# Moving the choice of experts on VectorE from a pair's last slot to the next pair's first slot

### What does this kernel compute?

```python
x = x + tanh(g_xattn) * xattn(layernorm(x), ctx, ctx)      # 16 heads of 16, D = 256
xf = layernorm(x)
logits = xf @ Wg                                           # 2048 tokens x 16 experts
_, topi = jax.lax.top_k(logits, 2)
gates = softmax(where(mask(topi), logits, -inf))
for e in range(16):
    h = silu(xf @ W1[e] + b1[e]) * (xf @ W11[e] + b11[e])
    y = y + (h @ W2[e] + b2[e]) * gates[:, e, None]
z = silu(xf @ Ws1 + bs1) * (xf @ Ws11 + bs11) @ Ws2 + bs2
x = x + tanh(g_ffn) * (y + z)
```

### Which lines change?

`choose(j - 1)` no longer follows `choose_copy(j - 1)` in the last slot of pair j. It is called one pair later, as `choose(j - 2)` in the first slot, behind that slot's row maxima and reciprocal and ahead of the statistics of the second layer norm. In the last pair the choice for the pair before stays in the last slot. The choices for pairs 0 to 5 move; the instructions of a choice are the same.

```diff
                     if not behind and u == 0:
                         copy_xnT(j + 1)
+                    if behind and u == 0 and not (isinstance(j, int) and j < 2):
+                        choose(j - 2)
 
                     if behind and u < 2:
                         ln2_stats(j - 1, u)
...
                     if behind and u == 3:
                         choose_copy(j - 1)
-                        choose(j - 1)
+                        if isinstance(j, int) and j == LAST:
+                            choose(j - 1)
```

### What did one profiled run look like?

One profiled execution on the slowest core, in us unless ns is written; L12 is line 12 of the kernel. 1 busy time (PEld: TensorE's weight loads), 2 busy tenths in 40 slices (PEclk: granted clock), 3 DMA queues, 4 the chain that ended last, 5 costly groups with the idle time before them and its releaser, 6 DMA issues.

```text
span 591.1 us, 11866 instructions
## 1 busy us (share of the span) xinstructions
PE 554.5 (94%) x3212; PEld 441.8 (75%) x3213; DVE 361.8 (61%) x860; ACT 226.5 (38%) x760; POOL 337.0 (57%) x278
## 2 busy tenths in 40 slices
PE   5889999999977999978999999999999999999995
PEld 4556666666656888756888888888888888888884
DVE  5658888888765652224566655555666555445685
ACT  1797787688695211111222222212222222232331
POOL 5587899999775256660445745474454550236660
PEclk9999999999998999989999999999999999999999
DMA  7571001001111153243255877558557210113324
GB/s 276 238 302 50 12 27 37 18 18 35 27 74 26 74 175 137 98 151 121 86 205 206 273 279 256 194 187 296 185 184 268 80 52 20 33 58 89 87 75 143
DMA packets 32321, 76.07 MB, mean 129 GB/s; under 512 B 4896, under 2 KB 21408, under 8 KB 29344
## 3 DMA queue, kind: packets, MB, share of 16 engines
q1 hardware_dynamic: 12944, 51.52, 24.1%
q10 hardware_dynamic: 16272, 15.74, 8.3%
q0 software_dynamic: 3072, 8.39, 4.4%
HBM read 54.93 MB, written 18.61 MB: 124 GB/s over the span
## 4 chain that ended last, share of the span: by engine, by line
PE 69%; POOL 12%; issue 7%; another core or an unknown queue 4%; DVE 3%; ACT 3%; POOLq 1%; ACTq 0%; DVEq 0%
PE mid L678 14%; PE big L659 7%; PE big L661 7%; PE big L660 7%; POOL arena L1358 5%; PE big L580 4%; PE big L578 4%; PE big L579 4%; PE mid L669 3%; ACT arena L764 2%; POOL arena L1344 2%; PE work L427 2%; PE work L643 2%; PE last L597 2%
## 5 line engine op out<-in xcount | busy, mean ns | idle before, releaser
L833 ACT ACTIVATE last<-arena 128x512 f32<-128x512 f32 x47 | 28.3, 602 | 185.7 <-DVE arena L1236 185.7
L764 ACT ACTIVATE arena<-big,nmax 128x128 f32<-128x128 f32 x256 | 90.0, 388 | 12.4 <-DVE nmax L949 12.3
L678 PE MATMUL mid<-dring,arena 128*128 x376 | 88.9, 379 | 0.0
L1236 DVE TENSOR_TENSOR arena<-big,bring 128x512 f32<-128x512 f32 x47 | 32.5, 692 | 90.3 <-PE big L661 90.3
L659 PE MATMUL big<-u_hi,xsT_hi 128*128 x188 | 82.9, 441 | 1.7 <-issue 1.7
L661 PE MATMUL big<-u_hi,xsT_lo 128*128 x188 | 74.4, 396 | 0.0
L1358 POOL TENSOR_TENSOR arena<-arena,rinv 128x1024 f32<-128x1024 f32 x32 | 60.7, 1897 | 23.6 <-DVE rinv L957 23.6
L1374 POOL TENSOR_TENSOR u_lo<-arena,u_hi 128x2048 fp32r<-128x2048 f32 x16 | 73.3, 4584 | 1.3
L660 PE MATMUL big<-u_lo,xsT_hi 128*128 x188 | 73.8, 392 | 0.0
L678 PEld LDWEIGHTS mid<-dring,arena 128*128 128x128 f32 x376 | 67.8, 190 | 7.4
L1452 POOL TENSOR_TENSOR pool_mark<-mhalf 128x1 f32<-128x1 f32 x15 | 2.9, 193 | 108.2 <-PE big L661 91.3
(11 more groups left out here) (162 smaller groups left out, 1162.0 us busy)
## 6 DMA issues: line engine op xcount, KB each, us to landing
arena<-up_w_dram SPq DMA_DIRECT2D x16, 1024.0 KB, 7.6
bring<-expert_bias_dram SPq DMA_DIRECT2D x16, 640.0 KB, 5.3
dring<-down_w_dram SPq DMA_DIRECT2D x18, 512.0 KB, 3.3
sorted_y<-arena ACTq DMA_DIRECT2D x47, 128.0 KB, 1.8
arena<-sorted_x ACTq DMA_DIRECT2D x43, 128.0 KB, 2.1
sorted_x<-dring SPq DMA_DIRECT2D x3, 1536.0 KB, 8.6
dring<-up_w_dram SPq DMA_DIRECT2D x2, 1024.0 KB, 4.7
xf_all<-xfs SPq DMA_DIRECT2D x16, 128.0 KB, 2.0
```

The costliest lines, as they stand in the source:

```text
L678: i = mm(mid[:, 1, 0:D], gT[:, p, c, :], dring[:, slot, c * D:(c + 1) * D], start=(c == 0), stop=(c == HC - 1))
L764: i = nc.scalar.activation(probs[:, u % 2, h, :], big[:, u % 2, h // 4, (h % 4) * CTX:(h % 4 + 1) * CTX], ACT.Exp, bias=nmax[:, u % 2, h:h ...
```

### What were the times without the change?

| profiled execution | |
|---|---|
| its time | 593.29 us |
| its span in the trace | 591.1 us |
| PE (TensorE) busy | 554.5 us, 94% |
| DVE (VectorE) busy | 361.8 us, 61% |
| POOL (GpSimd) busy | 337.0 us, 57% |
| ACT (ScalarE) busy | 226.5 us, 38% |
| chain that ended last, shares | PE 69%, POOL 12%, issue 7%, DVE 3%, ACT 3% |
| 100 to 125 us, busy of 25 us | PE 23.91, DVE 21.23, ACT 19.50, POOL 22.48 |

### Did it help?

The kernel now needs 1.6% more time.

The changed kernel takes 602.17 us (median of 10 runs, 596.86 to 606.66), and the kernel before 591.9 us beside it (10 runs): a ratio of 1.0157 with a 95% interval of 1.0111 to 1.0203. It is slower by 1.6%. The medians differ by 10.3 us, and the means by 9.3 us without two executions of the changed kernel in a slower state (606.15 and 606.66 us), which the ratio leaves out. The profiled execution took 599.07 us, with a span of 597.3 us.

The account below looks back on a forecast made before the run. It took the attention stage as the bound, with GpSimd nearly always busy and waiting only for VectorE's reciprocal. 594 us plus 6 to 9 for six moved choices, less some slack, gave about 600.5 us, range 593.5 to 606.

Parts of the forecast that it names:

- only part of the time given up at the pair's end is won: VectorE at the pair's end: row maxima start at about 104.7 instead of 106.13 us, gaining only 1.4 of 3.6 us.
- the copy of the keys, and behind it the second addition of attention, come later: VectorE, first slot: key copy ends at 111.0 to 112.8 against 109.89 us; second addition starts 1.0 to 2.7 us later.
- its own terms: VectorE from about 106.1 us: choice 2.2 to 4 us, two statistics 0.8 us each, copy of the keys 0.88 us.
- GpSimd then waits longer for the reciprocals in the second slot: GpSimd, second slot: its 0.38 us wait for VectorE's reciprocal grows, as that comes behind the later second addition.
- The choice's length: VectorE, first slot: the moved choice takes 2.2 to 4 us, as GpSimd runs long operations back to back there.
- The step that missed: Whole kernel: six moved choices at 1 to 1.5 us each add 6 to 9 us to 594, less some slack.
- some slack: Pairs outside the loop may absorb part of the 6 to 9 us; no size of its own given.
- TensorE's product at 1.13 us: TensorE, attention: the output product waits for the copy of the keys, then takes 1.13 us before the second addition.
- The way to the other side: VectorE: choice takes 1.5 us in a former wait, earlier maxima save GpSimd about 0.5 us a pair: 591 us; no chance given.

### Why was the prediction right, and the step in which it missed?

**The cause.** The choice (the two largest logits of each token, their indices and marks) now stands on VectorE ahead of the copy of the next pair's keys out of PSUM. TensorE, which works in program order, waits for that copy before its second output product of the attention, since the product goes into the buffer in which the keys lie. In the four pairs of the loop this wait was 1.48 to 2.88 us; before, the product had no such wait. The next addition, the row maxima and the reciprocals that GpSimd waits for stand behind that product. With the choice moved to just behind the copy of the keys, still in the first slot, the kernel took 586.52 us against 587.02 of the kernel before (ratio 1.0001, 0.9970 to 1.0031); with it just ahead of that copy, 598.32 us (1.0176, 1.0122 to 1.0229).

**What was forecast and came.** The prediction was slower, 600.5 us in a range of 593.5 to 606; the time was 602.17 us, ratio 1.0157 (1.0111 to 1.0203). Of its steps these came, the second in its size only with the clock's help:
- That only part of the time given up at the pair's end is won, since the row maxima must wait for the scores: in one pair they start 2.6 us after the logits are copied, as forecast, against 4.0 before. ScalarE's wait for them fell from 12.3 to 5.9 us, but its wait for transposed probabilities grew from 23.0 to 37.9 us.
- That the copy of the keys, and behind it the second addition of attention, come later, the addition by 1.0 to 2.7 us. In the same pair the addition came 11.05 us after the logits against 9.16, so 1.9 us later, but 0.94 us of that is a product slowed by the clock (2.07 us instead of 1.13). The copy of the keys ended 8.7 us after the logits, against 7.8 before; the forecast end, 111.0 to 112.8 us, is 8.9 to 10.7 by that count, and its own terms add up to 0.2 us less. Where the clock held behind a wait of about 1.5 us, the addition was 0.9 to 1.1 us later than in the same pair before: the late copy alone gives the low end.
- That GpSimd then waits longer for the reciprocals in the second slot: 2.52 us in one pair, against 0.38 in a pair before.

**The choice's length** was put at 2.2 to 4 us, with GpSimd's long operations holding it up. In the loop it took 2.3 us in one pair (110.65 to 112.94) and 3.3 us in another, where its one-hot compare alone took 1.70 us beside a normalisation. Moved behind the copy of the keys, where GpSimd runs one-column operations, the whole choice took 1.5 us. So the term was right, in the lower half of its bounds for the usual pair. The Trainium skill ("SBUF — State Buffer", section "Who interferes with whom") says that a VectorE instruction with two SBUF inputs contends with a GpSimd instruction that reads SBUF, and that the later one fully blocks. The traces agree for GpSimd's long operations: the compare took 0.84 and 1.70 us and ended 0.08 to 0.09 us after the operation that it met. They differ for its one-column operations: moved behind the copy of the keys, the compare took 0.23 us (88.84 to 89.07 us) inside one of 0.55 us (88.56 to 89.11 us), which did not hold it up.

**The step that missed** is the sum: six moved choices at 1 to 1.5 us each, less some slack, put at 6.4 us on a kernel of 594.09 us. Only the four pairs of the loop (pairs 2 to 5) lost time, 9.26 us together in the profile, or 2.3 us each; pairs 6 and 7 lost none there. Pair 7 took 19.19 us in that profile and 20.75 in a second one, against 19.59 before, with the clock at 0.50 for part of it in all three. In pair 6 the second addition came 9.3 us after the logits were copied both before and after, because there it is the inverse deviation from GpSimd that it waits for. The number of pairs was too high and the price of one too low, so the two errors pull against each other. What they left, 6.4 us against the measured 9.3, was partly hidden by the starting time: the kernel before took 591.9 us over ten runs, 2.2 us less than the three runs from which the forecast set out. That 600.5 came so near to 602.17 us is therefore in part luck.

**Why one cost more.** The forecast took TensorE's product at 1.13 us, its length at full clock. Where it did stay at 1.00, a pair took 22.57 us against 21.44, which is 1.1 us and within the forecast. But behind an idle stretch of 1.5 to 2.9 us the granted clock fell to 0.50, the 1.2 GHz level, in three of the four pairs, and the product took up to 2.07 us instead of 1.13. The wait had become a wait and a slow restart. With five matmuls of constants put into the idle stretch the clock stayed at 1.00 and the loop took 91.68 us, against 95.62 and 94.30 in two profiles of the changed kernel and 86.36 before. The kernel with them measured 1.0102 (1.0056 to 1.0148) beside 1.0151 (1.0095 to 1.0207) of the changed one, which alone would not tell them apart. So 5.3 us of the loss in the loop is the wait itself, and the rest is the clock: 3.9 us in one profile of the changed kernel, 2.6 us in the other.

**The way to the other side** that was named, the choice falling between GpSimd's operations at 1.5 us and filling a wait, is what happened with the choice behind the copy of the keys, and it was worth nothing measurable: a pair took about 21.5 us as before.

### What carries over to other kernels?

Work that nobody waits for is cheap only in a gap of its own engine's queue; before moving it, look at what stands directly behind the new place, and above all at a copy out of PSUM that TensorE needs. Here the place of one call in the order of one slot, just ahead of such a copy or just behind it, was worth 1.8%. When a move makes TensorE idle, read the granted clock behind the gap before pricing it at the wait alone.

### What did the hardware show that was not expected?

The clock did not follow the length of the gap. It fell behind waits of 1.48, 1.50, 2.20 and 2.88 us and held behind others of 1.47, 1.48, 1.50, 1.75 and 2.21 us, in the same place of the same loop and for the changed kernel from one execution to the next. Once fallen, it stood at 0.50 for some 3 us (115.6 to 119.0 us in the profile) while TensorE was busy. In the loop such a pair was 1.3 us longer than the same pair with the idle stretch filled. The clock also fell behind the loop in every profile, that of the kernel before included. The Trainium skill ("TensorE: Matmul & The Clock Gate", section "What's actually happening") has two levels of that clock, 1.2 and 2.4 GHz; the profile agrees, with 0.50 and 1.00 in whole windows.

The choice's four-column copy on VectorE took between 0.17 and 1.82 us, by which operation of GpSimd it met: the 1.82 us were beside a normalisation of 1.90 us.
